# The last layer norm of a two-step graph layer: mean taken from ScalarE's row sum, root and shift made for groups of tiles

### Which function is being tuned?

```python
h = jnp.maximum(_layernorm(x, axis=-1), 0.0)
# the graph layer, X = h
S = S + jnp.eye(n)
Rf = S / jnp.clip(S.sum(axis=1, keepdims=True), 1e-12)
Rb = S / jnp.clip(S.sum(axis=0), 1e-12)[:, None]
Xf, Xb, Xa = (X, X, X)
Z = jnp.zeros_like(X)
for s in range(STEPS):                        # STEPS = 2
    A = _adj_from_feats(Xa, W1, W2, W3)       # 2048 x 2048 softmax, kept to the largest entries of mass 0.9
    Xf = Rf @ Xf
    Xb = Rb @ Xb
    Xa = A @ Xa
    Z = Z + (Xf @ U1[s] + Xb @ U2[s] + Xa @ U3[s])
Y = X + Z
mu = Y.mean(axis=-1, keepdims=True)
var = Y.var(axis=-1, keepdims=True)
return x + (Y - mu) / jnp.sqrt(var + LN_EPS) * gamma + beta
```

### What was edited?

ACT's row sum is taken with a scale of -1/D and goes straight into `mean`, so POOL's instruction for the mean and its semaphore are gone. POOL's three instructions for root and shift work on the columns of a group of `OUT_ROWS` (4, 4, 4, 3 and 1 tiles) in one round, once the last tile of the group has its squares; ACT then normalizes all tiles of the group one after the other. `rowsum` and `y_sum` no longer share storage, as `y_sum` is gone.

```diff
+LAST_OF = [last for _, last in OUT_ROWS]
...
-            def set_mean(a):
-                pool.wait_ge(y_summed, a + 1)
-                pool.tensor_scalar(mean[:, a:a + 1], y_sum[:, a:a + 1], -1.0 / D, None, ALU.mult).then_inc(mean_set, 1)
-
-            def set_scale(a):
-
-                col = slice(a, a + 1)
-                pool.wait_ge(y_squared, a + 1)
+            def set_scales(n):
+
+                first, last = OUT_ROWS[n]
+                cols = slice(first, last)
+                pool.wait_ge(y_squared, last)
                 seq.settle()
-                seq.step(pool.tensor_scalar(sq_sum[:, col], sq_sum[:, col], 1.0 / D, LN_EPS, ALU.mult, ALU.add))
-                seq.step(pool.tensor_tensor(rstd[:, col], sq_sum[:, col], power[:, 0:1], ALU.pow))
-                pool.tensor_tensor(sq_sum[:, col], mean[:, col], rstd[:, col], ALU.mult).then_inc(scale_set, 1)
+                seq.step(pool.tensor_scalar(sq_sum[:, cols], sq_sum[:, cols], 1.0 / D, LN_EPS, ALU.mult, ALU.add))
+                seq.step(pool.tensor_tensor(rstd[:, cols], sq_sum[:, cols], power[:, 0:last - first], ALU.pow))
+                pool.tensor_tensor(sq_sum[:, cols], mean[:, cols], rstd[:, cols], ALU.mult).then_inc(scale_set, 1)
...
             for n in range(5, NT + 8):
                 if live(n - 1):
                     bracket_guess(0, n - 1)
-                if live(n - 7):
-                    set_mean(n - 7)
-                if live(n - 8):
-                    set_scale(n - 8)
+                if n - 7 in LAST_OF:
+                    set_scales(LAST_OF.index(n - 7))
                 if live(n - 2):
                     bracket_guess(2, n - 2)
...
             def sum_rows(a):
                 act.wait_ge(acc_read, NT + a + 1)
                 wait(act, y_summed, a)
-                nc.scalar.activation(y_junk[:, 0, :], hy[:, a, :], ACT.Copy, accum_out=y_sum[:, a:a + 1], saturate=False).then_inc(y_summed, 1)
+                nc.scalar.activation(y_junk[:, 0, :], hy[:, a, :], ACT.Copy, scale=-1.0 / D, accum_out=mean[:, a:a + 1], saturate=False).then_inc(y_summed, 1)
 
             def sum_squares(a):
-                act.wait_ge(mean_set, a + 1)
+                act.wait_ge(y_summed, a + 1)
...
-            def normalize(a):
-                act.wait_ge(scale_set, a + 1)
-                nc.scalar.activation(hy[:, a, :], hy[:, a, :], ACT.Identity, bias=sq_sum[:, a:a + 1],
-                                     scale=rstd[:, a:a + 1]).then_inc(y_normed, 1)
+            def normalize(n):
+                first, last = OUT_ROWS[n]
+                act.wait_ge(scale_set, n + 1)
+                for a in range(first, last):
+                    nc.scalar.activation(hy[:, a, :], hy[:, a, :], ACT.Identity, bias=sq_sum[:, a:a + 1],
+                                         scale=rstd[:, a:a + 1]).then_inc(y_normed, 1)
+
+            def last_norm(n):
+                if n - 7 in LAST_OF:
+                    normalize(LAST_OF.index(n - 7))
+                if live(n - 7):
+                    sum_squares(n - 7)
+                if live(n - 6):
+                    sum_rows(n - 6)
...
                 if live(n):
                     evaluate(0, n)
-                if live(n - 8):
-                    normalize(n - 8)
-                if live(n - 7):
-                    sum_squares(n - 7)
-                if live(n - 6):
-                    sum_rows(n - 6)
+                last_norm(n)
```

More of the change, by code:

```diff
@@ L199, in gnn_kernel @@
         expo, _ = sb("expo", [P, STEPS])
-        rowsum, o = sb("rowsum", [P, NT])
-        y_sum = at("y_sum", [P, NT], F32, o)
+        rowsum, _ = sb("rowsum", [P, NT])
         sq_sum, _ = sb("sq_sum", [P, NT])
@@ L222, in gnn_kernel @@
         x_again_loaded, stored = sem("x_again_loaded"), sem("stored")
-        y_summed, mean_set, y_squared, scale_set, y_normed = (sem("y_summed"), sem("mean_set"), sem("y_squared"),
-                                                              sem("scale_set"), sem("y_normed"))
+        y_summed, y_squared, scale_set, y_normed = sem("y_summed"), sem("y_squared"), sem("scale_set"), sem("y_normed")
         s_loaded = [sem("s_loaded0"), sem("s_loaded1")]
```

### What did one profiled run look like?

The page is one execution under the profiler, slowest core; times in us unless marked ns, Lnnn a source line. Parts: engine busy times, 40 slices in busy tenths (PEclk is TensorE's granted clock), DMA queues, the critical chain, the costliest instruction groups (busy, mean ns, idle before and its releaser), DMA issues. The chain is left out here.

```text
span 999.9 us, 14247 instructions
## 1 busy us (share of the span) xinstructions
PE 837.7 (84%) x4326; PEld 701.5 (70%) x4326; DVE 754.1 (75%) x1966; ACT 553.9 (55%) x745; POOL 557.0 (56%) x1440
## 2 busy tenths in 40 slices
PE   0887999999999989899694888887789888879993
PEld 0776887878788878698684777666577666658772
DVE  6768899899989987343756887697878768779753
ACT  3365666666666663358654746557665655763203
POOL 3025445654566452156877577787777778776103
PEclk9977999999999999989897999998899888889997
DMA  5049667757776760000000412222211120722301
GB/s 177 1 139 282 175 216 200 237 184 217 204 232 191 201 195 6 1 1 1 1 1 1 178 75 85 86 85 84 86 50 44 76 85 9 256 85 76 114 22 43
DMA packets 25300, 109.99 MB, mean 110 GB/s; under 512 B 2944, under 2 KB 10880, under 8 KB 19072
## 3 DMA queue, kind: packets, MB, share of 16 engines
q1 hardware_dynamic: 22912, 92.23, 25.5%
q0 software_dynamic: 2304, 16.78, 8.7%
HBM read 73.35 MB, written 35.65 MB: 109 GB/s over the span
## 5 line engine op out<-in xcount | busy, mean ns | idle before, releaser
L1009 ACT COPY pt<-trp 128x512 f32<-128x512 f32 x128 | 72.3, 588 | 221.1 <-PE trp L780 195.0
L989 ACT ACTIVATE junk<-e,tr 128x2048 fp8e4<-128x2048 f32 x64 | 128.1, 2002 | 71.1 <-POOL tr L431 44.5
L794 PE MATMUL ms<-xa,pt 128*128 128x256 f32 x512 | 136.4, 420 | 33.1 <-ACT pt L1009 33.1
L794 PEld LDWEIGHTS ms<-xa,pt 128*128 128x128 f32 x512 | 104.7, 213 | 51.6 <-issue 37.0
L997 ACT ACTIVATE junk<-e,tr 128x2048 fp8e4<-128x2048 f32 x64 | 128.2, 2003 | 4.6
L794 PE MATMUL ms<-hy,pt 128*128 128x256 f32 x512 | 115.9, 379 | 0.8 <-ACT pt L1009 0.8
L1254 DVE SCALAR_TENSOR_TENSOR win<-e,tr 128x1024 f32<-128x1024 f32 x64 | 82.5, 1289 | 45.1 <-POOL tr L310 43.8
L1265 DVE MAX8 cand<-win 128x8 f32<-128x128 f32 x512 | 105.3, 279 | 2.2
L794 PEld LDWEIGHTS ms<-hy,pt 128*128 128x128 f32 x512 | 94.8, 190 | 13.4 <-issue 1.2
L780 PE MATMUL trp<-ident,e 128*128 128x128 f32 x512 | 75.2, 288 | 25.9 <-DVE p_inv L1393 24.4
L746 PE MATMUL acc<-h_split,st_hi 128*128 128x512 f32 x256 | 96.1, 414 | 0.0
(11 more groups left out here) (229 smaller groups left out, 2119.5 us busy)
## 6 DMA issues: line engine op xcount, KB each, us to landing
s_rows<-in_adj_dram SPq DMA_DIRECT2D x16, 1024.0 KB, 8.8
st_store<-st_hi SPq DMA_DIRECT2D x32, 512.0 KB, 3.1
st_store<-st_lo SPq DMA_DIRECT2D x32, 512.0 KB, 4.1
colacc<-in_adj_dram POOLq DMA_DIRECT2D x16, 1024.0 KB, 11.1
st_even<-st_store SPq DMA_DIRECT2D x8, 2048.0 KB, 8.1
st_odd<-st_store SPq DMA_DIRECT2D x8, 2048.0 KB, 8.1
x_in<-in_x_dram SPq DMA_DIRECT2D x2, 1024.0 KB, 7.1
x_again<-in_x_dram SPq DMA_DIRECT2D x1, 2048.0 KB, 11.7
```

The lines of the kernel that those rows point to most:

```text
L794: last = nc.tensor.matmul(ms[:, 0:D], pt[:, j % 2, b, :], rhs[:, i, :], start=(i == 0), stop=(i == NT - 1))
L989: nc.scalar.activation(junk[:, :], e[:, k, :], ACT.Relu, bias=tr[:, k, 0:1], scale=-1.0, accum_out=gs[:, k, 0:1], saturate=False).then_inc ...
L1009: nc.scalar.copy(pt[:, j % 2, :, :], trp[j % 2][:, :]).then_inc(pt_copied, 1)
```

### How fast was the old version?

| | us |
|---|---|
| median of 3 runs | 1004.78 |
| lowest, highest | 1003.75, 1005.34 |
| the profiled execution's own time | 1003.5 |
| its span | 999.9 |
| busy: PE, DVE | 837.7, 754.1 |
| busy: POOL, ACT | 557.0, 553.9 |

### Did it help?

Faster: a run takes 0.94% less time than it did.

The changed kernel takes 995.17 us in the median of 4 runs (993.85 to 996.11), the kernel before 1004.47 us (1003.75 to 1005.34) on the same chip. The ratio is 0.9906, 95% interval 0.9889 to 0.9923: 7.7 to 11.2 us less.

What follows compares the result with a forecast made beforehand. POOL's chain, with its wait for ACT's sums, was taken to close each round up to 15, then DVE and PE to the end. 1004.8 - 8.2 (loop) - 2 (tail) = 994.6; predicted 994.5 us, range 991.5 to 998.0.

Steps and rivals of the forecast that it cites:

- The round is closed by POOL, and PE and DVE have slack for a shorter one: Step 2: POOL's tiny instructions plus its wait for ACT close a round; 27.9 us without norm work, 29.3 with it.
- The size of the loop's gain: Rounds 7 to 15 of step 2: six times 1.4 and three times about 0.25, some 9.2 us, less 1 us.
- Four normalizations in a row delay ACT's sums: Rounds 12 and 16: the burst delays ACT; with POOL reaching the third guess early, 1 us taken off.
- The four normalizations ahead of DVE's last tile cost 1.5 us: Behind the last product: tiles 8 to 11 normalized in a burst ahead of DVE's last tile, about 1.5 us lost.
- The end gives about 2 us net: Tail behind the last product: the ping-pong between POOL and ACT goes, about 2 us net gained.
- The rival: Step 2: busier PE and DVE close the round, bursts delay ACT, 1006.5 us; slower by over 0.2% had chance 0.03.

### Why was the prediction right, and which of its terms were off?

The main cause of the measured gain is that POOL's own work ahead of the first guess closes the round of step 2, and the change takes most of the last norm's work out of it. With instructions of the same kind and size put back there, on a scratch tile nobody reads, the kernel took 1005.09 us where the changed one took 995.17 and the kernel before 1004.45. With the norm's instructions all kept but moved to where POOL waits for ACT, it took 994.62 us.

At the same mean granted clock of PE, 0.939 of full speed, executions with POOL's time put back had spans of 1001.1 to 1001.9 us and one with the instructions moved had 992.5 us, so the clock does not make this difference.

**The round is closed by POOL, and PE and DVE have slack for a shorter one: right, but a round did not lose exactly what POOL lost.** The forecast read this from two neighbouring kinds of round before, 27.9 us without norm work and 29.3 with it. After the change the rounds with no norm work on POOL take 27.9 to 28.6 us, where the kernel before had 29.3 to 29.7 in rounds 8 to 10 and 12 to 14. PE and DVE, though busier (84% and 76% of the span after), had slack for it, as the shorter rounds show.

**The size of the loop's gain: 2.1 us too high.** Forecast were 9.2 us (1.4 in each of six rounds, about 0.25 in each of rounds 7, 11 and 15, which lose only the mean), less 1 us for ACT's four normalizations in a row and for POOL's waits. Measured are 7.2 us in rounds 6 to 15, and then 1.2 us lost between round 15 and ACT's last copy for PE, 6.1 us net. The six rounds gave 0.9 to 1.6 us each, 7.5 in all for 8.4; in five of them, 8, 9, 10, 12 and 14, POOL now comes to the third guess ahead of ACT's sums and waits about 0.5 us. The other three rounds gave -0.2 us together for the 0.75 forecast. The forecast left out that in rounds 11 and 15 the root of four columns takes 1.02 us against 0.57 for one, more than the 0.3 us of the mean that is gone. And round 11 got 0.55 us longer: DVE held up an instruction of POOL's second guess there, which took 2.42 us, and the grouped instructions stood behind it.

**Four normalizations in a row delay ACT's sums: right.** In round 16 POOL stood 2.38 us before its third guess, and counted from the start of the round the guess ended 1.1 us later than in the kernel before (18.8 against 17.7 us); DVE's next masking ended 1.1 us later too (39.2 against 38.1). The stretch from round 15 to ACT's last copy for PE shows this less clearly. It is 99.85 us before and 99.63 with only the mean moved to ACT, and 100.82 to 101.02 us in the kernels with the grouping. But it is 100.77 us too in the kernel that only moved the instructions into POOL's wait, which has single normalizations. There the third guess and the masking are on time (17.6 and 38.0 us), and the loss comes behind products of PE that ran longer at the lower clock, 3.75 us for eight against 2.55. For the same delay in round 12 there is little to see: POOL waited 0.54 us there.

**The four normalizations ahead of DVE's last tile cost 1.5 us: right.** From ACT's last copy for PE to the last sum into the last tile it is 5.87 or 5.88 us in the three kernels that normalize tile by tile, and 7.34 or 7.35 us in the three with the grouping. The forecast gave the 1.5 us without a row; four normalizations in a row took ACT 2.07 us there, and one takes 0.60.

**The end gives about 2 us net: right, a little low.** This was an estimate without a sum, from waits of 1.53 us. The stretch behind the last tile's sums fell from 11.09 to 7.26 us, 3.8 us; less the 1.5 us, 2.4 us net. Both parts of the change have a share: it is 9.02 us with only the mean moved to ACT and 9.18 with only the grouping. With the mean on ACT, POOL can start on a root as soon as the squares are there, and two of ACT's waits for it fall from 1.53 to 0.81 us; with the grouping as well, three of the last four normalizations go in one piece.

The sum of the stretches is 7.2 - 1.2 - 1.5 + 3.8 = 8.4 us (after rounding), against 10.2 forecast and 9.3 measured between the medians (interval 7.7 to 11.2). The two profiled executions differ by 9.6 us; the other 1.2 lie ahead of round 6, where the code is the same, and are no gain of the change. The forecast time, 994.5 us (its own sum is 994.6), came within 0.7 us of the measured one, while its terms together are 1.8 us above the stretches; that the total fits better than its terms do is luck. The rival, that the round is closed by PE and DVE and POOL's saving turns into waiting, falls: with POOL's time put back, rounds 6 to 15 went from 283.91 to 293.57 us.

The two parts do not add up. Alone the mean on ACT is worth 5.3 to 8.6 us and the grouping 4.8 to 8.1, both together 7.7 to 11.2. In the rounds the grouping alone gained 8.4 us and both together 7.2. In the kernel with the grouping alone POOL's mean fills time in which it would else wait for ACT's sums. Half of the 1.2 us by which both together are slower there lies in round 11 (29.77 against 29.12 us). With both, DVE's masking instruction starts 8.64 us into the round and holds up POOL's second guess for 2.42 us, and the grouped instructions follow; with the grouping alone it starts at 9.90 us and holds up the last grouped instruction, 1.36 us long, so that the third guess starts 12.29 us into the round instead of 12.86. What moves DVE's instruction was not isolated, nor the rest of the 1.2 us.

### What carries over to other kernels?

When engines hand work round in a loop, find the one whose own instructions close the round (here the one that is 55% busy, not the one at 84%), and look for a round in the trace that lacks the work in question: the difference between two rounds is about the price (1.4 us here, of which 0.9 to 1.6 came back). Work that nobody waits for can be dropped, done for several tiles at once, or moved behind the instruction that releases the other engine; the last gave the same time here with no instruction removed. Batching has a price of its own, as the batch stands in one piece ahead of the next urgent work.

### What did the runs show of the hardware?

One POOL instruction in nearly every round takes about 1 to 2.2 us longer than its usual time (1.4 to 2.2 in rounds 6 to 16 of the kernel after), and which one it is changes from kernel to kernel and round to round. It is the one that meets DVE's masking instruction, a scalar-tensor-tensor that takes two inputs from SBUF, here the same row of e twice. DVE's and POOL's timelines, kernel after, round 16:

```profile
883.29 2.28 DVE L1369 MATCH_REPLACE8 e<-ties,e 128x2048 f32<-128x2048 f32 x1
885.61 2.37 DVE L1390 SCALAR_TENSOR_TENSOR e<-e,t_star 128x2048 f32<-128x2048 f32 x1
...
884.25 0.30 POOL L290 TENSOR_SCALAR guess_pad<-tr,tail 128x1 f32<-128x1 f32 x1
...
885.19 0.37 POOL L299 TENSOR_SCALAR lo<-tr,guess_pad,lo 128x1 f32<-128x1 f32 x1
885.53 2.52 POOL L301 TENSOR_SCALAR hi<-tr,guess_pad,hi 128x1 f32<-128x1 f32 x1
```

Beside the match-replace, which lasts nearly as long, POOL's instructions keep their 0.30 us; beside the scalar-tensor-tensor the one at 885.53 takes 2.52 us instead of 0.37 and ends as DVE's does. The Trainium skill, page "SBUF — State Buffer", section "Who interferes with whom", states that a DVE instruction with two SBUF inputs contends with a GpSimd instruction that reads SBUF, over a shared pair of ports that only one of them holds at a time, while one with at most one SBUF input, outside DVE's 2-port modes, leaves GpSimd alone. This trace agrees, with 2.52 us against 0.37 beside the one and an unchanged 0.30 beside the other. DVE's window search is of the same kind, and in round 16 the POOL instruction beside it, at 890.74 us, takes 1.28 us instead of 0.19.

A consequence that I had not counted on: where in POOL's chain the block falls changes when the chain is shortened. Taking 1.4 us out of it shortened a round by 0.9 to 1.6 us; the block has a part in that spread, as the rows of round 11 show, beside POOL's waits for ACT, and the two were not told apart.
